# Cross-attention with a mixture of experts on one core: the batch versions' code laid out anew, and the order of two early loads

**Trace summary.** The page is one execution under the profiler, slowest core; times in us unless marked ns, Lnnn a source line. Parts: engine busy times, 40 slices in busy tenths (PEclk is TensorE's granted clock), DMA queues, the critical chain, the costliest instruction groups (busy, mean ns, idle before and its releaser), DMA issues.

```text
span 779.2 us, 16027 instructions
## 1 busy us (share of the span) xinstructions
PE 707.2 (91%) x4767; PEld 569.2 (73%) x4768; DVE 460.9 (59%) x1476; ACT 253.4 (33%) x808; POOL 296.1 (38%) x359
## 2 busy tenths in 40 slices
PE   0879999988789999999986989999999998999996
PEld 0558888854658988888855767777777777888884
DVE  6455777763375766666635545454444547777775
ACT  0045566651246555566610112222221220000000
POOL 5132334431351334443215917925970004222221
PEclk9999999998999999999998999999999999999998
DMA  9550111220050011113017216735233324222322
GB/s 344 171 191 16 42 41 41 69 71 31 20 189 17 20 40 42 42 40 136 29 37 263 82 55 193 257 102 175 94 94 108 108 81 135 84 91 89 92 88 67
DMA packets 39490, 75.72 MB, mean 97 GB/s; under 512 B 7632, under 2 KB 13776, under 8 KB 38928
## 3 DMA queue, kind: packets, MB, share of 16 engines
q1 hardware_dynamic: 26688, 40.27, 16.0%
q0 software_dynamic: 7568, 25.43, 10.0%
q10 hardware_dynamic: 5184, 9.44, 3.3%
HBM read 48.65 MB, written 26.48 MB: 96 GB/s over the span
## 4 chain that ended last, share of the span: by engine, by line
PE 77%; DVE 11%; issue 5%; ACT 3%; DMA 2%; SPq 1%; POOL 0%; DVEq 0%; POOLq 0%; ACTq 0%
PE s_ps L942 13%; PE o_ps L868 10%; PE s_ps L975 8%; PE m_ps L806 8%; PE s_ps L799 7%; PE o_ps L992 5%; PE p_ps L858 5%; PE m_ps L962 4%; PE s_ps L830 3%; PE o_ps L962 3%; PE m_ps L734 3%; PE m_ps L842 2%; PE p_ps L734 2%; PE s_ps L893 1%; ACT probs L1044 1%
## 5 line engine op out<-in xcount | busy, mean ns | idle before, releaser
L942 PE MATMUL s_ps<-big_r,q_r 128*128 x432 | 103.4, 395 | 1.9 <-issue 1.8
L868 PE MATMUL o_ps<-bias_v,p_sb 128*128 128x96 f32 (+2 forms) x768 | 102.0, 277 | 1.8 <-ACT p_sb L1048 1.8
L868 PEld LDWEIGHTS o_ps<-bias_v,p_sb 128*128 128x128 f32 x768 | 95.0, 194 | 8.9 <-issue 3.8
L942 PEld LDWEIGHTS s_ps<-big_r,q_r 128*128 128x128 f32 x432 | 79.9, 188 | 24.0 <-issue 8.1
L1044 ACT ACTIVATE probs<-probs,neg_max 128x128 f32<-128x128 f32 (+1 forms) x192 | 81.4, 430 | 39.2 <-DVE neg_max L1248 39.2
L1048 ACT COPY p_sb<-p_ps 128x512 f32<-128x512 f32 x96 | 54.4, 584 | 109.9 <-PE p_ps L858 109.8
L975 PE MATMUL s_ps<-big_r,q_r 128*128 128x512 f32 x312 | 74.6, 395 | 0.7 <-DVE q_r L1335 0.7
L654 POOL DMA_INDIRECT expert_in<-h_sb,slot_u x32 | 33.9, 1061 | 104.0 <-DVE slot_u L1300 98.2
L975 PEld LDWEIGHTS s_ps<-big_r,q_r 128*128 128x128 f32 x312 | 57.6, 188 | 12.7 <-DVE q_r L1335 0.9
L806 PE MATMUL m_ps<-big,o_t 128*128 128x512 f32 x128 | 63.2, 631 | 3.0 <-ACT o_t L1035 3.0
L799 PE MATMUL s_ps<-x_t,big 128*128 128x128 f32 x512 | 62.4, 278 | 2.0 <-ACT x_t L1032 2.0
(11 more groups left out here) (230 smaller groups left out, 1347.3 us busy)
## 6 DMA issues: line engine op xcount, KB each, us to landing
expert_out<-probs ACTq DMA_DIRECT2D x36, 256.0 KB, 2.0
big<-in_L_ffn_routed_w_dram SPq DMA_DIRECT2D x12, 512.0 KB, 7.4
big<-in_L_ffn_routed_w_dram POOLq DMA_DIRECT2D x12, 512.0 KB, 5.8
x_sb<-expert_in SPq DMA_DIRECT2D x19, 256.0 KB, 2.6
xn<-expert_in SPq DMA_DIRECT2D x19, 256.0 KB, 2.8
x_sb<-in_x_dram SPq DMA_DIRECT2D x17, 256.0 KB, 2.6
big<-in_mask_BxSxS_bk_dram SPq DMA_DIRECT2D x4, 1024.0 KB, 9.0
out_dram<-acc SPq DMA_DIRECT2D x16, 256.0 KB, 2.0
```

Source lines behind the costliest of these rows:

```text
L868: ins = nc.tensor.matmul(o_ps[:, h * DH:h * DH + cols], p_sb[n % 2][:, k * P:(k + 1) * P], vals[width][:, tile_k * D + h * DH:tile_k * D + ...
L942: ins = nc.tensor.matmul(bank[k], row_part[k][i][:, c * P:(c + 1) * P], big_r[:, ds(at[k] + (ring_at[j] + c * 2 * F), 2 * F)], start=c == ...
```

**Starting point.**

- median of 3 runs: 785.48 us (781.45 to 787.13)
- profiled execution, its own time: 780.92 us
- its span in the trace: 779.2 us
- PE, PEld, DVE, ACT, POOL busy: 91%, 73%, 59%, 33%, 38%
- mean granted TensorE clock: 0.983
- chain of waits, share by engine: PE 77%, DVE 11%, issue 5%, ACT 3%, DMA 2%, SPq 1%
- attention, first batch, scores of its first tile: at 42.31 us
- attention, second batch, scores of its first tile: at 222.45 us
- first matmuls of the shared experts: at 422.0 us

**Reference program.**

```python
x = x + xattn(layernorm(x), ctx, ctx, mask, Wq, bq, Wk, bk, Wv, bv, Wo, bo, 16)   # masked scores are -inf
x = x + ffn(layernorm(x), router_w, router_b, routed_w1, routed_w3, routed_w2, shared_w1, shared_w3, shared_w2)

# ffn
logits = xf @ router_w + router_b
topk_vals, topk_idx = jax.lax.top_k(logits, 2)
gates = softmax(where(chosen, logits, -inf))
routed_out = sum_e gates[:, e] * (silu(xf @ w1[e]) * (xf @ w3[e])) @ w2[e]
shared_out = the same for two shared experts, without gates
```

**Change tried.** The two versions of the second batch now stand inside each version of the first, so that four sequences of two batches exist, and the two-tile version stands first in each pair. The two widths are read once, ahead of both batches, and a new entry of `win_tab` says whether the first batch takes one tile and both fit two. `OLD_ALONE` stands at the end of either version of the first batch, behind the pair. On SyncE the first mask rows and the x rows of the second tile are asked for ahead of wo (`load_weights(3)`) and no longer behind it. The body of `batch` is otherwise the same.

```diff
@@ -258,7 +258,7 @@
         fill_f = sb("fill_f", [P, E])
         fill_u = sb("fill_u", [P, E], U32)
         spare_u = sb("spare_u", [P, 1], U32)
-        win_tab = sb("win_tab", [1, 8], I32)
+        win_tab = sb("win_tab", [1, 2 * B + 2], I32)
         iota_k = sb("iota_k", [P, KTILES])
         iota_u = sb("iota_u", [1, UNITS_TAB])
         slot_g = [sb(f"slot_g{i}", [P, 2], U32) for i in range(2)]
@@ -405,32 +405,41 @@
 
             engine.wait_ge(win_ok, 1)
             narrow = engine.value_load(win_tab[0:1, 2 * B:2 * B + 1], min_val=0, max_val=1)
-            with engine.If(narrow == 1):
-                for b in range(B):
-                    one = engine.value_load(win_tab[0:1, B + b:B + b + 1], min_val=0, max_val=1)
-
-                    def batch(width, b=b):
-                        f = b * TB
-                        order = STEPS[width]
-                        tile(width, entry_order(width), {"old": f - 1, "after": f, "early": f} if b else {"after": f}, first=True, b=b)
-                        tile(width, order, {"next": f, "after": f + 1, "start": f}, first=True, b=b)
-                        tile(width, order, {"new": f, "next": f + 1, "after": f + 2})
-                        with engine.Fori(1, TB - 2) as i:
-                            tile(width, order, {"old": f + (i - 1), "new": f + i, "next": f + (i + 1), "after": f + (i + 2)})
-                        tile(width, order, {"old": f + (TB - 3), "new": f + (TB - 2), "next": f + (TB - 1)})
-                        tile(width, order, {"old": f + (TB - 2), "new": f + (TB - 1), "last": f + (TB - 1)})
-
-                    with engine.If(one == 1):
-                        batch(ONE)
-                    with engine.Else():
-                        batch(TWO)
+            one_first = engine.value_load(win_tab[0:1, 2 * B + 1:2 * B + 2], min_val=0, max_val=1)
+            second = engine.value_load(win_tab[0:1, B + 1:B + 2], min_val=0, max_val=1)
+
+            def batch(width, b):
+                f = b * TB
+                order = STEPS[width]
+                tile(width, entry_order(width), {"old": f - 1, "after": f, "early": f} if b else {"after": f}, first=True, b=b)
+                tile(width, order, {"next": f, "after": f + 1, "start": f}, first=True, b=b)
+                tile(width, order, {"new": f, "next": f + 1, "after": f + 2})
+                with engine.Fori(1, TB - 2) as i:
+                    tile(width, order, {"old": f + (i - 1), "new": f + i, "next": f + (i + 1), "after": f + (i + 2)})
+                tile(width, order, {"old": f + (TB - 3), "new": f + (TB - 2), "next": f + (TB - 1)})
+                tile(width, order, {"old": f + (TB - 2), "new": f + (TB - 1), "last": f + (TB - 1)})
+            
+            with engine.If(one_first == 1):
+                batch(ONE, 0)
+                with engine.If(second == 0):
+                    batch(TWO, 1)
+                with engine.Else():
+                    batch(ONE, 1)
                 tile(ONE, OLD_ALONE, {"old": NT - 1})
             with engine.Else():
-                with engine.Fori(0, B) as b:
-                    kv_stage(b)
-                    with engine.Fori(0, TB) as i:
-                        tile(WIDE, STEPS[WIDE], {"new": b * TB + i})
-                tile(WIDE, "new e_split, new again, new rows_end", {"new": NT - 1})
+                with engine.If(narrow == 1):
+                    batch(TWO, 0)
+                    with engine.If(second == 0):
+                        batch(TWO, 1)
+                    with engine.Else():
+                        batch(ONE, 1)
+                    tile(ONE, OLD_ALONE, {"old": NT - 1})
+                with engine.Else():
+                    with engine.Fori(0, B) as b:
+                        kv_stage(b)
+                        with engine.Fori(0, TB) as i:
+                            tile(WIDE, STEPS[WIDE], {"new": b * TB + i})
+                    tile(WIDE, "new e_split, new again, new rows_end", {"new": NT - 1})
 
 
         @block.sync
@@ -498,53 +507,62 @@
 
             sp.wait_ge(win_ok, 1)
             narrow = sp.value_load(win_tab[0:1, 2 * B:2 * B + 1], min_val=0, max_val=1)
-            with sp.If(narrow == 1):
-                for b in range(B):
-                    one = sp.value_load(win_tab[0:1, B + b:B + b + 1], min_val=0, max_val=1)
-
-                    def batch(width, b=b):
-                        first = sp.value_load(win_tab[0:1, b:b + 1], min_val=0, max_val=TK - width.keys)
-                        for n in range(2):
-
-                            src = ctx_rows[ds(b * TK + first + n * P, P), :] if width is TWO else \
-                                ctx_rows[ds(b * TK + first + n * (P // 2), P // 2), :]
-                            dst = ctx_sb[n] if width is TWO else ctx_sb[0][n * (P // 2):(n + 1) * (P // 2), :]
-                            sp.dma_start(dst, src).then_inc(ctx_in, 16)
-                        if b == 0:
-                            load_weights(3)
-                        mask_load(width, b * TB, first)
-                        x_load(b * TB + 1, (b * TB + 1) * P)
-
-                        x_load(b * TB + 2, (b * TB + 2) * P)
-                        mask_load(width, b * TB + 1, first)
-
-                        wait_apart(sp, v_ps, BASE + 2 * (b + 1), sp_waited)
-                        load_experts(*shared, b * (SHARED // B), SHARED // B, shared_in)
-                        load_experts(*routed, b * (EARLY // B), EARLY // B, early_in[b])
-                        tiles(width, b, first, begun=1)
-
-                    with sp.If(one == 1):
-                        batch(ONE)
-                    with sp.Else():
-                        batch(TWO)
+            one_first = sp.value_load(win_tab[0:1, 2 * B + 1:2 * B + 2], min_val=0, max_val=1)
+            second = sp.value_load(win_tab[0:1, B + 1:B + 2], min_val=0, max_val=1)
+
+            def batch(width, b):
+                first = sp.value_load(win_tab[0:1, b:b + 1], min_val=0, max_val=TK - width.keys)
+                for n in range(2):
+
+                    src = ctx_rows[ds(b * TK + first + n * P, P), :] if width is TWO else \
+                        ctx_rows[ds(b * TK + first + n * (P // 2), P // 2), :]
+                    dst = ctx_sb[n] if width is TWO else ctx_sb[0][n * (P // 2):(n + 1) * (P // 2), :]
+                    sp.dma_start(dst, src).then_inc(ctx_in, 16)
+                mask_load(width, b * TB, first)
+                x_load(b * TB + 1, (b * TB + 1) * P)
+                if b == 0:
+                    load_weights(3)
+
+                x_load(b * TB + 2, (b * TB + 2) * P)
+                mask_load(width, b * TB + 1, first)
+
+                wait_apart(sp, v_ps, BASE + 2 * (b + 1), sp_waited)
+                load_experts(*shared, b * (SHARED // B), SHARED // B, shared_in)
+                load_experts(*routed, b * (EARLY // B), EARLY // B, early_in[b])
+                tiles(width, b, first, begun=1)
+            
+            with sp.If(one_first == 1):
+                batch(ONE, 0)
+                with sp.If(second == 0):
+                    batch(TWO, 1)
+                with sp.Else():
+                    batch(ONE, 1)
                 spare_zeros()
-
                 sp.wait_ge(o_proj_ps, NT)
             with sp.Else():
-                load_weights(3)
-                with sp.Fori(0, B) as b:
-                    with sp.Fori(0, KTILES) as n:
-
-                        sp.wait_ge(v_ps, BASE + b * KTILES + n)
-                        sp.dma_start(ctx_sb[0], ctx_rows[ds(b * TK + n * P, P), :]).then_inc(ctx_in, 16)
-                    mask_load(WIDE, b * TB, 0)
-                    x_load(b * TB + 1, (b * TB + 1) * P)
-                    tiles(WIDE, b, 0)
-                spare_zeros()
-                sp.wait_ge(o_proj_ps, NT)
-                load_experts(*shared, 0, SHARED, shared_in)
-                for b in range(B):
-                    load_experts(*routed, b * (EARLY // B), EARLY // B, early_in[b])
+                with sp.If(narrow == 1):
+                    batch(TWO, 0)
+                    with sp.If(second == 0):
+                        batch(TWO, 1)
+                    with sp.Else():
+                        batch(ONE, 1)
+                    spare_zeros()
+                    sp.wait_ge(o_proj_ps, NT)
+                with sp.Else():
+                    load_weights(3)
+                    with sp.Fori(0, B) as b:
+                        with sp.Fori(0, KTILES) as n:
+
+                            sp.wait_ge(v_ps, BASE + b * KTILES + n)
+                            sp.dma_start(ctx_sb[0], ctx_rows[ds(b * TK + n * P, P), :]).then_inc(ctx_in, 16)
+                        mask_load(WIDE, b * TB, 0)
+                        x_load(b * TB + 1, (b * TB + 1) * P)
+                        tiles(WIDE, b, 0)
+                    spare_zeros()
+                    sp.wait_ge(o_proj_ps, NT)
+                    load_experts(*shared, 0, SHARED, shared_in)
```

(3 more changed lines are left out.)

**Predicted.** The prediction took the kernel to be bound by TensorE (91% busy), but not at the three places changed. It summed 785.5 - 5.5 (passage) - 0.6 (start) + 1.0 (end) = 780.4 us, range 774.5 to 786.0.

**Effect.** Faster: a run takes 0.59% less time than it did.

| | before | after |
|---|---|---|
| median | 783.24 us (776.42 to 788.62, 18 runs) | 778.56 us (774.30 to 782.67, 18 runs) |
| ratio after to before | | 0.9941, 95% interval 0.9922 to 0.9960 |
| profiled execution, its own time | 780.92 us | 779.28 us |
| its span in the trace | 779.2 us | 777.5 us |
| mean granted TensorE clock | 0.983 | 0.975 |

The kernel became 4.7 us faster by the medians (the runs before are now 18, taken beside those after; their median lies 2.2 us under the 785.48 us of the first three runs). The two traces differ by only 1.7 us, because the profiled execution before lies 2.3 us under its median and that after 0.7 us above. The traces therefore tell where time moved, and the ratios how large the gain is over many executions.

A forecast was written before the change was run, and what follows sets the result against it.

The forecast's parts named there:

- The forecast's own rival: Passage: VectorE's 11 us is first fetch of new code and stays, added jump costs TensorE 5.40 us; near 791 us, no chance given.
- The passage, forecast to give 5.5 us: First to second batch: jumps removed, TensorE waits of 1.6 and 3.5 us and part of 1.20 us saved, about 5.5 us.
- the sum of two like jumps: Passage: VectorE's 11.00 us idle read as two taken jumps, out over the unused version and into the other, each fetching code.
- The start, forecast to give 0.6 us: First loads: sooner x gains about 1.0 us, extra product and reads take back about 0.4 us; 0.6 us gained.
- Sooner x: Start: x no longer waits behind the 1 MB of wo, about 1.0 us gained.
- The added product and reads of widths ahead of the branch: Start: the extra product and reads of widths ahead lose about 0.4 us.
- The end of the second batch, forecast to lose 1.0 us: Ahead of last routing steps: new jump over the unused version, mostly hidden by dummy matmuls and h_sb wait; 1.0 us lost.
- The jump out of the branch: End of second batch: TensorE's 5.40 us idle read as one jump out of the branch.

**Why the prediction was right in its sum and wrong at the start.**

**The cause.** The kernel became faster because the second batch's two-tile code now follows the first batch's one-tile code, so that no engine jumps at the passage between the batches. Before, each engine jumped out over a version that wasn't used and into another, code was fetched behind the jumps, and VectorE stood idle for 11.00 us. From the last output projection of the first batch to the first scores of the second it took 31.0 us before and 24.9 us after. Two controls part the jumps from the read of the width that stood between the batches: with both jumps kept and the read moved away it took 30.1 us, and with the read put there but no jump 24.9 us. All eight kernels fall in two groups, 30.1 to 31.0 us with both jumps and 24.9 us in the five others. Between 190 and 222 us the two instruction queues moved 12 packets before, 2 after, and 13 with the jumps and no read. The branches alone, with the loads in their old order, gave the ratio of the whole change, 0.9941 (0.9915 to 0.9968).

One run seems to contradict: with both jumps kept and the widths read early the ratio was 0.9949 (0.9910 to 0.9988), nearly that of the change. Its executions had a higher granted clock (median 0.981 against 0.975 for the kernel before). Compared at a clock of 0.977, by a line of time against clock through all executions (an estimate), the kernel before takes 782.3 us, this one 781.4 us and the changed one 778.4 us. What raised its clock isn't known.

The forecast's own rival was that the 11 us is the first fetch of any new stretch of code and stays. It is out: the changed kernel enters the same two-tile code for the first time with no idle time on VectorE.

The Trainium skill, "Runtime: NRT & Kernel Launch", section "Instruction fetch mechanics", says that a taken branch to a target outside the pages held stops the engine until that page is fetched, and that fetching ahead is sequential. The trace agrees: 11.00 us idle on VectorE and 12 packets with the jumps, no idle time and 2 packets without.

**The passage, forecast to give 5.5 us: right in mechanism and size.** It gave 6.1 us between the two traces, and 5.5 us against a second kernel whose passage is that of before (30.4 us, with only the loads moved). The forecast took TensorE's own waits and not VectorE's 11 us: 1.57 us before its transposes, 3.48 us before the second K projection, and a part of 1.20 us before the scores. After, the first two were zero and the third 0.54 us, which is 1.57 + 3.48 + 0.66 = 5.7 us. The remaining 0.4 us lies in the same three stretches, which by their starts became 1.7, 3.7 and 0.7 us shorter. One thing was too simple: that the 11 us is the sum of two like jumps. With one jump alone, into an Else, VectorE idled 2.51 us, and nothing of it reached TensorE (24.9 us). What makes the pair so much dearer than the single one wasn't isolated.

**The start, forecast to give 0.6 us: the wrong sign.** Two terms stood there. Sooner x was put at 1.0 us; with the loads alone moved the first scores began at 41.16 us against 42.31, so 1.15 us, right. The added product and reads of widths ahead of the branch were put at 0.4 us; in the trace they cost 43.43 - 41.16 = 2.3 us, so the first scores came 1.1 us later than before. The forecast counted the instructions and not what the granted clock does behind them. By themselves they cost 0.6 us: the first transposes came at 28.26 us and, with the loads alone moved, at 27.64. The other 1.7 us is TensorE at half its clock. It was idle for 2.39 us ahead of the transposes and not 1.67; behind them five dummy matmuls held the query projection back by a further 0.8 us, and the projection itself took 4.56 us and not 3.73. The changed kernel and the kernel with the loads alone moved, the view by stretches, TensorE (stretch, us, busy and count, granted clock, DMA share, GB/s):

```profile
28.00:30.00 2.00, 1.74 (x8) 0.74 0.13 33
30.00:32.00 2.00, 2.00 (x9) 0.50 0.61 127
32.00:34.00 2.00, 2.00 (x18) 0.91 1.05 377
```

```profile
28.00:30.00 2.00, 2.00 (x16) 1.00 0.31 87
30.00:32.00 2.00, 2.00 (x21) 1.00 0.89 244
```

A granted clock of 0.50 is 1.2 GHz of 2.4. With the loads alone moved it stayed at 1.00. All four kernels with the product and all three reads ahead of the first batch show the fall, the other four don't. In the three besides the changed kernel it is longer: TensorE waited 3.15 to 3.60 us, since the dummy matmuls ahead had ended sooner, the clock was 0.50 from 28 to 34 us, and the first scores began at 44.58 to 44.91 us. The 44.58 us is of a kernel whose code up to there is that of the changed one, so the start lost between 1.1 and 2.3 us against the kernel before. A later start of the transposes alone doesn't bring the fall: in the kernel before with both widths read early they came at 28.55 us after a wait of 2.27 us, and the clock stayed at 1.00. What ties the fall to the added instructions isn't shown. With the product kept and the added read moved to between the batches the wait was 1.85 us, the clock stayed at 1.00 and the first scores began at 41.54 us, 0.4 us behind those with the loads alone moved, which is what the forecast had for this term. That kernel had 0.9911 (0.9883 to 0.9940), though the interval overlaps the change's own. The early loads gained nothing that shows in company of the reads: with wo first again the first scores (44.65 us) waited for no x either, TensorE itself set them. That agrees with 0.9941 for both kernels, whose intervals would also hide a microsecond.

**The end of the second batch, forecast to lose 1.0 us: right in mechanism, too small.** The new jump over the unused version costs VectorE 3.60 us idle. It was said to hide mostly behind dummy matmuls and the wait for h_sb, and 1.5 us came out in the open, as TensorE's way from the transposes of h_sb to the rank matmul grew from 4.07 to 5.57 us (2.4 and 2.1 us in two other kernels of the same layout). The forecast looked at TensorE's jump; it was VectorE's that showed, as the rank matmul waited 2.03 us for its `picked`. With the two-tile version in the Else, where nothing is jumped over at the end, the way was 4.07 us again. To the first matmuls behind the jump out of the branch the loss is larger: 12.02 us and 9.67 before, so 2.3 us (11.9 to 12.0 us in the three kernels with this end, 9.4 to 9.8 us in the three laid out as before). The forecast counted nothing for that second jump growing.

**The jump out of the branch.** The forecast read the 5.40 us idle on TensorE ahead of the shared experts as a jump. So it is: with no branches there was none. The way from the transposes of h_sb to the matmuls behind it fell from 12.02 to 4.18 us, by 7.8 us, and the kernel took 0.9845 (0.9809 to 0.9881) of the time before, 7.5 us below the changed kernel by the ratios (0.0096 of 783 us) and 6.1 us by the medians. The trace of the changed kernel has 6.25 us for this jump and 1.5 us for the one before it, 7.75 us in all.

**The sum.** Forecast 785.5 - 5.5 - 0.6 + 1.0, a gain of 5.1 us; measured 4.7 us. The traces alone add to less: 6.1 us gained at the passage, 1.1 lost at the start, 1.5 at the end, 0.85 at the jump out (6.25 against 5.40), and 0.9 in the first batch, between the first scores and the last output projection's end (150.0 against 149.1 us), whose code is the same but whose granted clock was 0.95 and not 0.97; this leaves 1.7 us. The 3 us between this and the medians is how far the two profiled executions lie from their own; the one before ran at a mean granted clock of 0.983, the one after at 0.975. That the sum came so near is in part luck: passage, start and end alone give 6.1 - 1.1 - 2.3 = 2.7 us in these traces, where the forecast added up 5.1: the passage was taken 0.6 us too low, the start 1.7 us and the end 1.3 us too well.

**What to carry to other kernels.**

Where code is specialised by data, lay the versions out so that the likely sequence runs straight on, and place what must be jumped over where the engine that waits has slack; here a jump on VectorE in the tail of a serial chain cost 1.5 to 2.4 us, while one at the passage, where TensorE had work, cost nothing, and TensorE's jump out of the branch took 5 to 6 us. Count a gain by the waits on the engine that sets the end, not by the idle time of the engine that stalls (11.00 us idle, 6.1 us gained). An added read ahead of the first matmul costs its own length only as long as the granted clock holds (0.4 to 0.6 us here, 2.3 us where it fell); look at the stretch behind it.

**What the hardware showed.**

At a taken jump an engine stood idle for microseconds. A jump alone into the other version left VectorE idle for 2.51 us, one over a version 3.60 to 4.51 us, the pair out over one version and into another 9.06 to 11.03 us, and TensorE idled 5.09 to 6.37 us at the jump out of the branch in seven traces, and not at all without it. The Trainium skill, "Advanced Engine Details and Errata", section "Control Flow Timing", has about 51 ns for a branch always taken and 108 ns for compare and branch; the measured jumps, with the code fetched behind them, are 20 times and more above that, and the measurement decides here.

A wait of 2.39 us in place of 1.66 us on TensorE, behind a run of five to six dummy matmuls in the trace, went with a clock of 0.50 in the stretch from 30 to 32 us and 0.8 us more for the same 32 matmuls. Waits of 3.15, 3.16 and 3.60 us at this place went with 0.50 from 28 to 34 us and 1.2 to 1.4 us more for these matmuls, waits of 1.85 and 2.27 us with 1.00 throughout.
